# Own banks for the maxima, projections between score matmuls, and all additions of probabilities on GpSimd, in a fused attention and feed-forward kernel

### What does this kernel compute?

```python
c_q, c_kv = h @ w_down_q.T, h @ w_down_kv.T              # h: layer norm of x
q = (c_q @ w_up_q.T).reshape(b, s, H, DH).transpose(0, 2, 1, 3)
k = (c_kv @ w_up_k.T).reshape(b, s, H, DH).transpose(0, 2, 1, 3)
v = (c_kv @ w_up_v.T).reshape(b, s, H, DH).transpose(0, 2, 1, 3)
q, k = rope(q), rope(k)
attn = softmax(einsum('bhqd,bhkd->bhqk', q, k) / sqrt(DH))
out = einsum('bhqk,bhkd->bhqd', attn, v)
out = out.transpose(0, 2, 1, 3).reshape(b, s, H * DH) @ w_out.T + residual
# then: x = layernorm(x + expert FFN), layernorm(x + linear-Taylor attention), layernorm(x + quantized LoRA FFN)
```

### Which lines change?

- The side work gets fixed banks: one for "diff" products, one for "half" products, one for projections, sums, outputs and turned shifts. Scores have a bank for each head and parity of the unit, in the last pair too, where before only three were used.
- Every block has at most one tile of maxima, in the same places. Ahead of the attention only 5 tiles of maxima are made instead of 8; tiles 5 to 7 of a pair are made in blocks 0 to 2 of the pair itself.
- Projections are put between the score matmuls of a block, opposite row half by row half, in blocks 1 and 4 (were 1 and 2, ahead of the block).
- The shifts are turned and placed in halves of 8 rows, at the ends of blocks 2 and 6.
- GpSimd adds all tiles of a chunk, 7 additions instead of 6, and VectorE's addition of the first two is dropped; the last additions of the last chunk stay on VectorE.
- The scaled block is made after units 4 and 12 instead of 5 and 13; the output projections stand at the ends of blocks 4 and 7 instead of 3 and 7.
- The key difference is taken from the float32 keys and no longer waits for their rounded copy; rope, copies and low parts have a new order in the blocks.

```diff
-PAIR_PROJECT_AT = {1: 0, 2: 1}
-FIRST_PROJECT_AT = {2: 0, 4: 1}
-FIRST_TAKE_AT = {3: 0, 5: 1}
-TAKE_AT, HI_AT = (2, 4), (8, 11)
-SUMS_AT, OUT_AT, TURN_AT = (1, 5), (3, 7), 6
-LAST_SUMS_AT, LAST_OUT_AT = (1, 4), (3, 6)
-SCALE_AT, LAST_SCALE_AT = (5, 13), (5, 10)
...
+FIRST_PAIR_PROJECT_AT, PAIR_PROJECT_AT = {2: 0, 4: 1}, {1: 0, 4: 1}
+FIRST_PROJECT_AT = {1: 0, 3: 1}
+FIRST_TAKE_AT = {2: 0, 4: 1}
+FIRST_TILES = 5
+HI_AT = {2: 1, 5: 0}
+SUMS_AT, OUT_AT = (1, 5), (4, 7)
+SCALE_AT, LAST_SCALE_AT = (4, 12), (4, 11)
+TURN_AT = {2: (0, 1), 6: (1, 0)}
+def tile_in(n, b):
+    m, k = (n, FIRST_TILES + b) if b < 3 else (n + 1, b - 3)
+    return (m, k) if m < PAIRS else None
...
+    order = [(("project", m, o, c), (4 * m + 2 * o + c) % BANKS) for m in range(2) for o in range(2) for c in range(NQC)]
+    order += [(("turn", 0, 0), 2)]
+    for n in range(PAIRS):
         for b in range(BLOCKS):
-            if b in PAIR_PROJECT_AT and n + 2 < PAIRS:
-                order += [("project", n + 2, PAIR_PROJECT_AT[b], c) for c in range(NQC)]
-            first, middle, last = maxima_in(n, b)
-            for tiles in (first, middle, last):
-                order += [(part, *x) for part in ("diff", "half") for x in tiles]
-            order += chunk_done_in(n, b)
-            if b == TURN_AT:
-                order += [("turn", n + 1)]
-    spare = [x for b in range(BLOCKS) for x in chunk_done_in(LAST, b)] + [("sum", LAST_CHUNK), ("out", LAST_CHUNK)]
-    return ({use: (i % BANKS, i // BANKS) for i, use in enumerate(order)} |
-            {use: (BANKS, i) for i, use in enumerate(spare)})
+            if projects_in(n, b) is not None:
+                order += [(("project", n + 2, projects_in(n, b), c), 0) for c in (1, 0)]
+            if tile_in(n, b):
+                order += [((part, *tile_in(n, b), h), bank) for h in (1, 0) for part, bank in (("diff", 1), ("half", 2))]
+            order += [(x, 0) for x in chunk_done_in(n, b)]
...
-    ADDS = TT - 2
+    ADDS = TT - 1
...
-                for k in range(2, LAST_SUMMED + 1 if chunk == LAST_CHUNK else TT):
+                for k in range(1, LAST_SUMMED + 1 if chunk == LAST_CHUNK else TT):
                     u = c * TT + k
-                    pool.wait_ge(exp_done, 2 * (UNITS * n + u + 1))
-                    added_up_to(pool, chunk, k - 1)
-                    pool.tensor_tensor(prob_sum[c][:], prob_sum[c][:], probs[u % 4][:], ALU.add).then_inc(added, 1)
+                    wait_probs(pool, UNITS * n + u)
+                    if k > 1:
+                        added_up_to(pool, chunk, k - 1)
+                    elif n > 0:
+                        wait_filled(pool, "sum", chunk - NQC)
+                    first = prob_sum[c] if k > 1 else probs[0]
+                    pool.tensor_tensor(prob_sum[c][:], first[:], probs[u % 4][:], ALU.add).then_inc(added, 1)
...
+                tile, o = tile_in(n, b), projects_in(n, b)
+                prepare(n, b)
+                if tile:
+                    keep_above(*tile, 1)
+                exponentials(n, u, 0)
+                if o is not None:
+                    take(n + 2, o, 1)
+                    exponentials(n, u + 1, 0)
+                    exponentials(n, u, 1)
+                else:
+                    exponentials(n, u, 1)
+                    exponentials(n, u + 1, 0)
+                if tile:
+                    keep_above(*tile, 0)
                 exponentials(n, u + 1, 1)
-                if b == 0 and n > 0:
-                    copy_o(2 * n - 1)
-                if b == BLOCKS // 2:
-                    copy_o(2 * n)
+                if o is not None:
+                    take(n + 2, o, 0)
...
+    def score_bank(u, h):
+        return ps_s[:, 2 * h + u % 2]
...
+            dve.wait_ge(rot_done, 2 * (m + 1))
...
-        def add_pair(chunk):
-            n, c = divmod(chunk, NQC)
-            dve.wait_ge(exp_done, 2 * (UNITS * n + c * TT + 2))
-            if n > 0:
-                wait_filled(dve, "sum", chunk - NQC)
-            dve.tensor_tensor(prob_sum[c][:], probs[0][:], probs[1][:], ALU.add).then_inc(pair_added, 1)
...
+            if b == 2 and 0 < n < PAIRS - 2:
+                rope_sin(m, 0)
+            if b == 3:
+                shift(n, 1)
+            if b == 3 and n == 0:
+                rope_sin(m, 0)
+            if b == 3 and n < LAST:
+                lo(n + 1, 1)
+            if b == 4 and m < PAIRS:
+                rope_add(m, 0)
+            if b == 4 and n == LAST:
                 t.first_lane.dequantise(dve)
+            if b == 5:
+                add_y(2 * n - 1) if n > 0 else None
+            if b == 6 and m < PAIRS:
+                rope_sin(m, 1)
+            if b == 7 and n < LAST:
+                shift(n + 1, 0)
+            if b == 7 and m < PAIRS:
+                lo(m, 0)
+        def behind(n, b):
+            m = n + 2
             if b == 0 and n == 0:
+                rope_sin(1, 0)
...
+        def scores_maxima_and_projection(n, u, m, k, o):
+            score(n, u, 0, 0)
+            diff(m, k, 1)
+            score(n, u, 0, 1)
+            half(m, k, 1)
+            score(n, u, 0, 2)
+            project(n + 2, o, 1, 0)
+            score(n, u, 0, 3)
+            project(n + 2, o, 1, 1)
+            score(n, u + 1, 0, 0)
+            project(n + 2, o, 1, 2)
+            score(n, u + 1, 0, 1)
+            score(n, u, 1, 0)
+            score(n, u + 1, 0, 2)
+            score(n, u, 1, 1)
+            score(n, u + 1, 0, 3)
+            score(n, u, 1, 2)
+            diff(m, k, 0)
+            score(n, u, 1, 3)
+            half(m, k, 0)
+            score(n, u + 1, 1, 0)
+            project(n + 2, o, 0, 0)
+            score(n, u + 1, 1, 1)
+            project(n + 2, o, 0, 1)
+            score(n, u + 1, 1, 2)
+            project(n + 2, o, 0, 2)
+            score(n, u + 1, 1, 3)
```

More of the change, by code:

```diff
@@ L367, in chunk_done_in, with turn_in @@
+def turn_in(n, b):
+    if b not in TURN_AT or n + TURN_AT[b][0] >= PAIRS:
+        return None
+    return n + TURN_AT[b][0], TURN_AT[b][1]
 def chunk_done_in(n, b):
-    sums, outs = sums_at(n)
-    return [(part, 2 * n - 1 + i) for part, at in (("sum", sums), ("out", outs)) for i in range(2)
+    return [(part, 2 * n - 1 + i) for part, at in (("sum", SUMS_AT), ("out", OUT_AT)) for i in range(2)
             if at[i] == b and 2 * n - 1 + i >= 0]
 def bank_uses():
-    order = [("project", 0, o, c) for o in range(2) for c in range(NQC)]
@@ L396, in latent_attention @@
+            order += [(x, 0) for x in chunk_done_in(n, b)]
+            if turn_in(n, b):
+                order += [(("turn", *turn_in(n, b)), 0)]
+    order += [(("sum", LAST_CHUNK), BANKS), (("out", LAST_CHUNK), BANKS)]
+    uses, count = {}, [0] * (BANKS + 1)
+    for use, bank in order:
+        uses[use] = bank, count[bank]
+        count[bank] += 1
+    return uses
 def latent_attention(nc, ctx, t, d):
@@ L463, in emptied, with wait_probs, wait_scores, swap @@
         return prep_read[uses[use][0]]
+    def wait_probs(engine, unit):
+        for h in range(2):
+            engine.wait_ge(exp_done[h], unit + 1)
+    def wait_scores(engine, units):
+        for h in range(2):
+            engine.wait_ge(qk_done[h], units)
     def added_up_to(engine, chunk, k):
[L467 to L470, removed]
+        engine.wait_ge(added, ADDS * chunk + max(k, 1))
     def sync(sp):
[L473 to L483, removed]
+        def swap(m, o):
+            for c in range(NQC):
+                wait_emptied(sp, "project", m, o, c)
+            for i in range(2):
+                sp.dma_start(swapped[o][i:P:2, :], rot[o][1 - i:P:2, :]).then_inc(swapped_in[o], 16)
+        def place_shift(m, c):
+            wait_emptied(sp, "turn", m, c)
             if m < 2:
@@ L487, in place_shift @@
                 row = slice(own[h].start, own[h].start + 1)
-                sp.dma_start(shift_rows[m % 2][row].bitcast(F32).rearrange("o (t q) -> o t q", t=TT),
-                             shift_fm[h * TT:(h + 1) * TT, :].bitcast(F32)).then_inc(shift_in, 16)
+                sp.dma_start(shift_rows[m % 2][row, c * QC:(c + 1) * QC].bitcast(F32).rearrange("o (t q) -> o t q", q=P),
+                             shift_fm[h:TT:2, :].bitcast(F32)).then_inc(shift_in, 16)
         later = list(t.w)
[L492 to L495, removed]
+        swap(0, 1)
+        swap(1, 0)
+        place_shift(0, 0)
+        swap(1, 1)
+        for n in range(PAIRS):
             if n + 2 < PAIRS:
-                swap(n + 2)
+                swap(n + 2, 0)
+            place_shift(n, 1)
+            if n + 2 < PAIRS:
+                swap(n + 2, 1)
             for name in later[n * len(later) // WEIGHT_PAIRS:(n + 1) * len(later) // WEIGHT_PAIRS]:
                 sp.dma_start(t.w[name][:], d[name]).then_inc(t.weights_in, 16)
-            place_shift(n + 1)
-        sp.wait_ge(shift_in, 32 * PAIRS)
+            if n < LAST:
+                place_shift(n + 1, 0)
+        sp.wait_ge(shift_in, 64 * PAIRS)
```

(205 more changed lines are left out.)

127 lines of the change are left out of this document (40 added, 87 removed).

### Where does the old version spend its time?

The page is one execution under the profiler, slowest core; times in us unless marked ns, Lnnn a source line. Parts: engine busy times, 40 slices in busy tenths (PEclk is TensorE's granted clock), DMA queues, the critical chain, the costliest instruction groups (busy, mean ns, idle before and its releaser), DMA issues. The chain is left out here.

```text
span 634.2 us, 8203 instructions; the slowest of 8 cores (629.6 to 634.2 us)
## 1 busy us (share of the span) xinstructions
PE 529.3 (83%) x2842; PEld 272.0 (43%) x2842; DVE 396.7 (63%) x827; ACT 328.1 (52%) x572; POOL 296.2 (47%) x139
## 2 busy tenths in 40 slices
PE   2676977988798698878969878989997897999885
PEld 1443533443353353434434434435443555444553
DVE  3758478368557738827754873335148877888475
ACT  2554664556466466636637554643444313888521
POOL 3522648294855858557494766775633100000000
PEclk9956889799899989979989998999998999999999
DMA  7100200020020002002001000000000000000000
GB/s 211 50 35 34 90 0 2 34 87 0 2 109 1 2 33 67 0 2 83 0 2 67 1 2 1 1 2 0 1 0 2 0 1 1 1 2 2 1 0 17
DMA packets 8123, 14.91 MB, mean 24 GB/s; under 512 B 2049, under 2 KB 4481, under 8 KB 8082
## 3 DMA queue, kind: packets, MB, share of 16 engines
q1 hardware_dynamic: 8082, 14.40, 6.8%
HBM read 6.20 MB, written 0.26 MB: 10 GB/s over the span
## 5 line engine op out<-in xcount | busy, mean ns | idle before, releaser
L548 POOL TENSOR_TENSOR prob_sum<-prob_sum,probs 128x1024 f32<-128x1024 f32 x92 | 240.5, 2614 | 149.3 <-DVE prob_sum L754 114.7
L603 ACT ACTIVATE probs<-ps_s 128x512 f32<-128x512 f32 x256 | 143.4, 601 | 48.8 <-PE ps_s L895 43.0
L737 DVE CUSTOM_DVE_ANT_0 above<-ps_p,above 128x512 f32<-128x512 f32 x112 | 76.4, 684 | 125.4 <-ACT above L590 125.2
L905 PE MATMUL ps_o<-probs,v_tm 128*64 128x512 f32 x512 | 126.6, 616 | 0.0
L590 ACT ACTIVATE above<-ps_p 128x512 f32<-128x512 f32 x112 | 67.3, 604 | 74.8 <-PE ps_p L940 74.2
L895 PE MATMUL ps_s<-q_hi,k_hi 64*128 64x512 f32 x256 | 105.4, 448 | 0.6
L895 PE MATMUL ps_s<-q_lo,k_hi 64*128 64x512 f32 x256 | 101.7, 428 | 0.0
L895 PE MATMUL ps_s<-shift_rows,minus_one 64*128 64x512 f32 x256 | 99.1, 417 | 1.4 <-DMA shift_rows<-shift_fm 1.4
L895 PE MATMUL ps_s<-q_hi,k_lo 64*128 64x512 f32 x256 | 99.5, 418 | 0.0
L895 PEld LDWEIGHTS ps_s<-q_hi,k_hi 64*128 64x128 f32 x256 | 48.5, 199 | 47.0 <-issue 31.4
L940 PE MATMUL ps_p<-k_diff,q_hi 64*128 64x512 f32 x112 | 52.1, 479 | 12.9 <-DVE shift_fm L745 6.0
(11 more groups left out here) (272 smaller groups left out, 795.5 us busy)
## 6 DMA issues: line engine op xcount, KB each, us to landing
swapped<-rot SPq DMA_DIRECT2D x30, 256.0 KB, 2.4
x_tm<-in_x SPq DMA_DIRECT2D x2, 256.0 KB, 4.1
probs<-in_wq SPq DMA_DIRECT2D x1, 512.0 KB, 6.3
probs<-in_wk SPq DMA_DIRECT2D x1, 512.0 KB, 7.6
cos<-in_cos SPq DMA_DIRECT2D x1, 512.0 KB, 8.7
sin<-in_sin SPq DMA_DIRECT2D x1, 512.0 KB, 11.6
prob_sum<-in_wo SPq DMA_DIRECT2D x2, 256.0 KB, 11.2
qweights<-in_qweights SPq DMA_DIRECT2D x1, 384.0 KB
```

Source lines behind the costliest of these rows:

```text
L548: pool.tensor_tensor(prob_sum[c][:], prob_sum[c][:], probs[u % 4][:], ALU.add).then_inc(added, 1)
L603: act.activation(probs[u % 4][:, h], ps_s[:, score_bank(i)], ACT.Exp, scale=DH ** -0.5).then_inc(exp_done, 1)
L737: dve.tensor_tensor_reduce(to, bank, to, 1.0, LOWEST, ALU.add, ALU.max, shift_tm[m % 2][:, h * TT + k:h * TT + k + 1]).then_inc(emptied("h ...
L905: last = pe.matmul(ps_o[own[h], :], t.v_tm[:, k], probs[u % 4][:, h], start=(k == 0), stop=(k == TT - 1))
```

### How fast was the old version?

| what | value |
| --- | --- |
| time, median of 3 runs | 640.43 us (635.89 to 640.48) |
| time of the profiled execution | 635.97 us |
| its span on the slowest core | 634.2 us |
| TensorE matmuls busy | 529.3 us, 83% |
| VectorE busy | 396.7 us, 63% |
| ScalarE busy | 328.1 us, 52% |
| GpSimd busy | 296.2 us, 47% |

### What happened to the run time?

The kernel now needs 6.4% less time.

The kernel after took 598.8 us (median of 4 runs, 595.1 to 630.0) against 638.4 us before; the ratio is 0.936, with a 95% interval of 0.929 to 0.943. That is some 40 us less, more than the forecast 28. The profiled execution has a span of 596.9 us on its slowest core (634.2 us before).

A forecast was written before the change was run, and what follows sets the result against it. The prediction took the middle of the attention as bounded by TensorE with short waits. It summed 640.4 - 27 (scaled block) - 11 (banks) - 2 (front, rope) + 12 (single buffers, turns) = 612 us, range 601 to 632.

The forecast's parts named there:

- the late start of GpSimd's chain: GpSimd starts each chunk late: 63.3 of 200 us idle end with VectorE's add; 27 of 31 us of waiting would go.
- separate banks: Side products: waits of maxima for shifts, projection copies and y (6.0, 5.3, 5.2 us) mostly go, 11 us gained.
- a shorter front: Three tiles of maxima move from ahead of the attention into it; with VectorE's rope of the second pair, 2 us gained.
- single buffers: Two parts of a maximum, behind VectorE operations of up to 2.8 us; about 12 us lost together with the turns.
- turned shifts: Two turns a pair wait for a maximum just made, 15 turns; within the about 12 us lost.
- The new orders: Three tiles of maxima moved into the attention and VectorE's rope of the second pair out of a row: 2 us gained.
- projections between the scores: TensorE's own work stays: the same matmuls, still alternating between row halves; no time counted.
- its bad case: 128 maxima, one bank each side: 0.35 us VectorE wait at each costs 45 us, about 647 us; slower had 0.07.

The follow-up runs named there:

- the late first difference: The kernel after with the first pair's key difference taken from the rounded keys again, once ScalarE has made them: 598.5 us against 637.2 us, ratio 0.939.

### Why was the prediction wrong?

**What made the kernel faster.** The main cause is that TensorE no longer waits for the scaled output block that GpSimd makes between its additions. That wait was 31.3 us in 13 places before and is absent after. With the GpSimd part of the change put alone into the kernel before, it took 609.8 us against 640.1 us (ratio 0.955), so this part brings about 29 of the 40 us. Within it the places count most: with the scaled block one unit earlier and the first output product one block later, and VectorE still adding the first two tiles, the kernel took 616.1 us against 638.1 us; with the addition handed to GpSimd and the places left it took 629.0 us. The prediction gave this part 27 us and said that GpSimd's 14 additions and two scalings, 40.6 us, fit into a pair. Both held (they take 41.9 us in a pair of 47.0 us). It gave the reason mainly as the late start of GpSimd's chain; the runs show that as the smaller half. In the kernel after, with VectorE adding the first two tiles again, the time was 593.2 us: there no gain of the transfer shows.

**The step that failed** is the rest of the sum. The prediction took 11 us for separate banks and 2 us for a shorter front, and 12 us against them for single buffers and turned shifts, so about 1 us in all. Measured, the rest brings 11 us (609.8 to 598.8 us), which put the time below the range. By difference it is made of two large pieces that the prediction had at next to nothing, about 40 us gained and 29 us lost:

- The new orders, forecast as part of the 2 us: with the projections ahead of the block and rotating banks the kernel took 569.5 us, and what then divides it from the kernel before with the GpSimd part alone (609.8 us) are the orders: the shorter front, one tile of maxima in every block, the places of projections, rope, copies and low parts, shifts turned in halves, the fourth score bank in the last pair. They are worth about 40 us, the largest miss. About 14 us of it lie ahead of the first output product (99.1 us against 113.1 us), the rest in the pairs behind (43.7 us against 47.8 us a pair). Between 100 and 400 us TensorE's waits fell from 26.5 to 12.0 us. The orders were not tried one by one, so which of them carries it stays open.
- The layout of the side products (fixed banks, projections between the scores), forecast as 11 us gained and 12 us lost: undoing both together brings 29 us (598.8 to 569.5 us), so the layout costs that much where the forecast had 1 us.

Term by term:

- Separate banks, forecast as 11 us gained: with the banks rotating again the kernel took 594.0 us, so no gain shows. What they took from waits for shifts and y they gave back at the single bank of the half products, where TensorE waits 34.8 us for VectorE's maxima.
- Single buffers, forecast with the turns as 12 us: the forecast took "operations of up to 2.8 us" as the delay, but missed that two stand in a row, the rope addition and the key difference at the end of a pair's block 0, and that each waits for GpSimd. It also left out the clock behind a pause.
- Projections between the scores, forecast as free because the matmuls are the same and still alternate: with them ahead of the block again, on rotating banks, the kernel took 569.5 us where it took 594.0 us. These 25 us are the price of the place together with the shared bank that comes with it, as the next part shows; how they divide is not shown.
- The front, forecast as 2 us: the scores start 11.1 us earlier, but with all eight tiles made ahead the kernel took 599.9 us (the scores started 8.1 us later and pair 0 ended 1.5 us earlier), and with the late first difference 598.5 us, so neither is a gain in time.

The parts do not add up singly; their worth depends on what else waits. One sum of the prediction is off as well: its bad case, 640.4 - 40 + 45, is 645 us and not 647.

**Where the projections' 25 us come from.** Rows of the kernel after, start and duration in us, from the timeline:

```profile
254.07 2.39 POOL L557 TENSOR_TENSOR prob_sum<-prob_sum,probs 128x1024 f32<-128x1024 f32 x1 [0.17 <-ACT probs L614]
254.22 3.33 DVE L701 TENSOR_TENSOR rot<-rot,swapped 128x1024 f32<-128x1024 f32 x1
256.42 3.32 POOL L557 TENSOR_TENSOR prob_sum<-probs 128x1024 f32<-128x1024 f32 x1
257.58 2.72 DVE L716 TENSOR_TENSOR k_diff<-rot 128x512 fp32r<-128x512 f32 x1
260.22 0.68 DVE L752 CUSTOM_DVE_ANT_0 above<-ps_p,above 128x512 f32<-128x512 f32 x1
...
260.96 0.79 PE L952 MATMUL ps_p<-k_hi,q_hi 64*128 64x512 f32 x1 [4.01 <-DVE shift_tm L752]
```

VectorE's addition starts at 254.22 us, while one of GpSimd runs that ends at 256.46 us; VectorE's ends 1.1 us after that, although it takes only 1.2 us where nothing meets it. GpSimd's next addition then takes 3.32 us instead of 2.4 us, and VectorE's key difference 2.72 us where it takes 0.7 us alone; it too ends 0.6 us after GpSimd's. So in these rows each engine's operation on two SBUF operands stands still until the other's has ended. The Trainium skill, "SBUF — State Buffer", section "SBUF: two separate sides", tells of a port pair of VectorE and GpSimd that is an exclusive lock held for the whole instruction; the trace agrees, with 3.33 us as 2.2 us of waiting and 1.1 us of work. The maximum comes at 260.2 us, and TensorE has stood for 4.01 us at the second half product of block 1, a block with projections.

The same two VectorE operations stand in the same place, and take as long, with rotating banks. First rows with the projections between the scores, then with them ahead of the block:

```profile
256.82 0.39 PE L959 MATMUL ps_p<-k_hi,q_hi 64*128 64x512 f32 x1
258.33 2.74 DVE L723 TENSOR_TENSOR k_diff<-rot 128x512 fp32r<-128x512 f32 x1
260.99 0.68 DVE L759 CUSTOM_DVE_ANT_0 above<-ps_p,above 128x512 f32<-128x512 f32 x1
261.73 0.79 PE L959 MATMUL ps_p<-k_hi,q_hi 64*128 64x512 f32 x1 [2.89 <-DVE shift_tm L759]
```

```profile
241.19 0.49 PE L953 MATMUL ps_p<-k_hi,q_hi 64*128 64x512 f32 x1 [0.26 <-ACT rot L575]
241.28 2.77 DVE L717 TENSOR_TENSOR k_diff<-rot 128x512 fp32r<-128x512 f32 x1
242.91 0.39 PE L953 MATMUL ps_p<-k_hi,q_hi 64*128 64x512 f32 x1
243.98 0.68 DVE L753 CUSTOM_DVE_ANT_0 above<-ps_p,above 128x512 f32<-128x512 f32 x1
```

With the projections ahead the second half product starts at 242.91 us, 1.1 us before VectorE begins to read the first one: it does not wait for that maximum at all. The reason is in the order of bank uses. Between the scores, a projection takes a bank between the two halves, and over three banks the second half product falls into the bank of the first; ahead of the block it falls into the bank of the first difference product, which ScalarE empties. In all 12 blocks with projections it is so, and the 16.2 us of waiting (10 places between 100 and 400 us) are gone with it. The place helps too: by the code the second half product is the 19th of the block's 26 score, maxima and projection matmuls with the projections between, and the 25th with them ahead. It comes 3.4 us behind the block's first matmul where TensorE had stood ready for it after some 2.4 us, so VectorE has about 1 us more. By an estimate from the rows that alone would not have been enough: in one bank the second half product would still have stood from 242.9 us until VectorE's maximum ended at about 244.7 us, some 1.8 us. Projections between the scores with an order of banks that keeps the halves apart, or ahead of the block with fixed banks, were not run.

The long wait costs more than its own time. TensorE in the kernel after, busy time (count), granted clock, DMA share, GB/s:

```profile
256.00:258.00 2.00, 0.95 (x10) 1.00 0.02 4
258.00:260.00 2.00, 0.00 (x0) 1.00 0.00 0
260.00:262.00 2.00, 1.04 (x6) 0.57 0.00 0
262.00:264.00 2.00, 2.00 (x10) 0.50 0.00 0
264.00:266.00 2.00, 2.00 (x8) 0.50 0.32 129
266.00:268.00 2.00, 2.00 (x8) 0.72 0.33 133
268.00:270.00 2.00, 2.00 (x18) 1.00 0.00 0
```

After 4 us of standing the granted clock is 0.50, that is 1.2 GHz instead of 2.4. TensorE works from 261 us on, and until 268 us it gives away 0.50 x 1.04 + (0.50 + 0.50 + 0.28) x 2 = 3.1 us on top of the 4.0 us. The first product behind it took 0.79 us, where such a product takes 0.39 us at full clock. This is the dearest of the six such waits from 100 to 400 us; behind the others 1.6 to 2.6 us were given away. In a middle pair on rotating banks, where the long wait is 2.9 us, 3.1 us show in the mean (46.8 against 43.7 us); with the projections ahead GpSimd is busy for 48 of 50 us and may hold the rest back, which was not tested. The Trainium skill, "TensorE: Matmul & The Clock Gate", section "What's actually happening", has it as "the default state is throttled, and activity releases the throttle"; the rows agree.

The same effect had stood in the kernel before, and the prediction did not count it: the wait of 3.2 us for the scaled block that ended at 110.6 us was followed by 0.50 until about 120 us.

```profile
108.00:110.60 2.60, 0.00 (x0) 0.91 0.01 2
110.60:113.00 2.40, 2.37 (x4) 0.50 0.00 0
113.00:115.00 2.00, 2.00 (x12) 0.50 0.00 0
115.00:118.00 3.00, 2.74 (x11) 0.50 0.00 0
118.00:122.00 4.00, 4.00 (x17) 0.71 0.01 2
```

From 113 to 400 us the granted clock was 0.95 before, and 0.98 with the GpSimd part alone.

### What carries over to other kernels?

A product at the end of a chain through other engines is best moved first: one block later, with the step ahead of it one unit earlier, it cost nothing and brought 22 us, more than making the chain shorter. Before a side product is moved in a rotation of banks, write down which bank each product then lands in: a use put between two halves can drop the second half into the bank of the first, and TensorE then waits for the slower reader. An experiment that moves work in such a rotation changes the banks with it, so print both before calling the place the cause. Price a wait of some 3 us on TensorE with the stretch at half clock behind it, and do not hang two two-operand VectorE operations in front of something that TensorE needs while GpSimd runs without a pause.

### What did the runs show of the hardware?

A VectorE addition of 128x1024 took 1.2 us alone and 3.3 us against a running GpSimd addition, and GpSimd's took 2.4 us or 3.3 us; the key difference of 128x512 went from 0.7 to 2.7 us. In the kernel before, the kernel after and the one with rotating banks, each of the 18 pauses of TensorE of 2.8 to 4.0 us between 100 and 440 us was followed by a granted clock of 0.50, and the clock was back at 1.00 after 3.5 to 10 us. Behind the pauses of 1.2 to 1.6 us in the same stretch, one of 1.58 us before 246.8 us of the kernel before among them, it stayed at 1.00. With no such long pause left, the clock was 1.00 in every 50 us from 100 to 400 us, with all eight cores at work.
